# Grouped attention: DVE updates x before a pair of maxima and divides the heads after it; PE projects values and turns h before a pair of scores

**Profiler page.** The page is one execution under the profiler, slowest core; times in us unless marked ns, Lnnn a source line. Parts: engine busy times, 40 slices in busy tenths (PEclk is TensorE's granted clock), DMA queues, the critical chain, the costliest instruction groups (busy, mean ns, idle before and its releaser), DMA issues. The chain is left out here.

```text
span 1623.6 us, 30279 instructions
## 1 busy us (share of the span) xinstructions
PE 1517.9 (93%) x10358; PEld 1229.3 (76%) x10358; DVE 1040.8 (64%) x2417; ACT 898.9 (55%) x2473; POOL 723.1 (45%) x875
## 2 busy tenths in 40 slices
PE   5999979999999999899997899889999999978998
PEld 2666658888888888688874545479999999967886
DVE  4666657777777776454445777545666565568886
ACT  2554447777777777432226777556666666542222
POOL 3655625555555555222233333113444444447675
PEclk9999989999999999899999999999999999999999
DMA  6000020000000000000012000110000000000000
GB/s 237 2 2 1 2 91 3 4 3 4 3 4 3 5 3 3 22 1 1 1 47 84 1 1 2 35 61 8 8 7 8 1 8 4 2 1 14 12 16 14
DMA packets 15465, 29.57 MB, mean 18 GB/s; under 512 B 1489, under 2 KB 11986, under 8 KB 14546
## 3 DMA queue, kind: packets, MB, share of 16 engines
q1 hardware_dynamic: 15314, 27.63, 4.7%
HBM read 25.53 MB, written 2.10 MB: 17 GB/s over the span
## 5 line engine op out<-in xcount | busy, mean ns | idle before, releaser
L1334 POOL TENSOR_TENSOR weights_even<-weights_even,cross_reciprocal 128x512 f32<-128x512 f32 x64 | 66.5, 1040 | 213.2 <-DVE cross_reciprocal L1535 213.2
L896 POOL TENSOR_TENSOR weights_odd_early<-weights_odd_early,cross_reciprocal 128x512 f32<-128x512 f32 x64 | 66.6, 1041 | 198.9 <-DVE cross_reciprocal L1029 198.9
L1408 ACT ACTIVATE weights_even<-bank,cross_shift 128x128 f32<-128x128 f32 x256 | 90.5, 366 | 88.1 <-DVE cross_shift L1527 88.1
L1096 PEld LDWEIGHTS bank<-ident,weights_odd_early 128*128 128x128 f32 x768 | 94.1, 141 | 44.9 <-issue 32.9
L1096 PE MATMUL bank<-ident,weights_odd_early 128*128 128x128 f32 x768 | 115.6, 273 | 2.7 <-DVE weights_odd_early L1012 2.2
L938 ACT ACTIVATE weights_odd_early<-bank,cross_shift,cross_q_rms 128x128 f32<-128x128 f32 x256 | 113.5, 455 | 3.1 <-DVE cross_shift L1006 3.1
L1772 POOL TENSOR_TENSOR mlp_low_inner<-mlp_inner,mlp_high_inner 128x512 fp32r<-128x512 f32 x36 | 48.7, 1353 | 131.7 <-ACT mlp_high_inner L1814 131.7
L2267 DVE TENSOR_REDUCE grouped_maxima<-bank 128x4 bf16<-128x512 f32 x128 | 82.3, 685 | 36.2 <-PE bank L2349 28.5
L1525 DVE TENSOR_REDUCE cross_maxima<-bank 128x4 f32<-128x512 f32 x64 | 44.2, 690 | 89.2 <-PE bank L1648 89.2
L397 POOL TENSOR_TENSOR causal_masked_maxima<-causal_maxima,causal_constants 128x512 bf16<-128x512 bf16 x64 | 67.0, 1069 | 61.8 <-DVE causal_maxima L529 61.8
L1110 PE MATMUL bank<-high_weights,cross_high 128*128 128x512 f32 x192 | 86.8, 452 | 1.2 <-DVE cross_low L1038 1.2
(11 more groups left out here) (346 smaller groups left out, 5278.3 us busy)
## 6 DMA issues: line engine op xcount, KB each, us to landing
weights_odd_early<-in_weights SPq DMA_DIRECT2D x2, 3072.0 KB, 15.1
weights_even<-in_weights SPq DMA_DIRECT2D x2, 2560.0 KB, 12.8
weights_even<-in_weights SPq DMA_DIRECT2D x2, 1732.0 KB, 8.7
weights_odd_late<-in_weights SPq DMA_DIRECT2D x2, 1536.0 KB, 8.5
x<-in_x SPq DMA_DIRECT2D x4, 512.0 KB, 8.0
out<-mx_result SPq DMA_DIRECT2D x16, 128.0 KB, 1.7
weights_even<-in_weights SPq DMA_DIRECT2D x2, 512.0 KB, 5.9
cross_context<-in_context SPq DMA_DIRECT2D x16, 64.0 KB, 1.8
```

The costliest lines, as they stand in the source:

```text
L896: pool.tensor_tensor(probs[x], probs[x], reciprocal[x][:, :].unsqueeze(2).to_broadcast([P, PER, P]), ALU.mult).then_inc(probs_divided, 1)
L1096: last = pe.transpose(bank[:, j * P:(j + 1) * P], source, core.ident[:, :])
L1334: pool.tensor_tensor(probs[x], probs[x], reciprocal[x][:, :].unsqueeze(2).to_broadcast([P, JOBS, P]), ALU.mult).then_inc(probs_divided, 1)
L1408: last = act.activation(probs[x][:, j, :], bank_scores[x][:, j * P:(j + 1) * P], ACT.Exp, scale=SCALE, bias=shift[x][:, j:j + 1], accum_ou ...
```

**Old kernel.**

- median of 3 runs: 1626.88 us (1621.05 to 1630.47)
- the profiled execution's own time, and its span: 1625.42 us, 1623.6 us
- grouped attention, first to last pair of scores: 857.0 to 1033.8 us
- 930 to 960 us: PE, DVE, ACT, POOL busy: 27.38, 22.00, 22.62, 12.36 us
- granted TensorE clock from 870 to 1040 us: 1.00
- row maxima of one slot (DVE L2267): 685 ns
- reciprocal of the sums (DVE L2286), heads divided (DVE L2288): 358 ns, 425 ns
- x updated (DVE L2297): 413 ns

**Computes.**

```python
x = x + _L1_attn_ref(_layernorm(x), Wq, bq, Wk, bk, Wv, bv, Wo, bo)
def _L1_attn_ref(x, Wq, bq, Wk, bk, Wv, bv, Wo, bo):
    Q = (x @ Wq + bq)   # 32 heads of 8
    K = (x @ Wk + bk)   # 8 groups of 8
    V = (x @ Wv + bv)   # 8 groups of 8
    scores = jnp.einsum('bgmqd,bgkd->bgmqk', Qg, K) / jnp.sqrt(8)
    attn = softmax(scores, axis=-1)
    out = jnp.einsum('bgmqk,bgkd->bgmqd', attn, V)
    return out.reshape(B, S, 256) @ Wo + bo
```

**Patch.** On DVE, `update_x(t - 2)` moves from between the two pairs of maxima of chunk 0 to ahead of both, and `normalise_heads(t - 1)` moves from ahead of both to between them. On PE, `project_values(t + 1)`, with its two waits, moves from behind `weigh_values` to ahead of chunk 1's second pair of scores, and `turn_h(t + 2)`, with its waits, moves from behind chunk 0's second pair of scores to ahead of it. Nothing is added or removed.

```diff
@@ DVE, step
+                if batch_there(t - 2):
+                    update_x(t - 2)
+                if batch_there(t + 1):
+                    row_maxima(t + 1, 1 - s, 0, 0)
                 if batch_there(t - 1):
                     normalise_heads(t - 1)
-                if batch_there(t + 1):
-                    row_maxima(t + 1, 1 - s, 0, 0)
-                if batch_there(t - 2):
-                    update_x(t - 2)
                 if batch_there(t + 1):
                     row_maxima(t + 1, 1 - s, 0, 1)
                     spread_shifts(t + 1, 0)
@@ PE, step
                 if batch_there(t):
                     scores(t, s, 1, 0)
                     scores_transposed(t, s, 0)
-                    scores(t, s, 1, 1)
-                if batch_there(t - 1):
-                    weigh_values(t - 1, 1 - s, 1)
                 if batch_there(t + 1):
                     pe.wait_ge(q_ready, t + 2)
                     pe.wait_ge(k_ready, t + 2)
                     project_values(t + 1)
+                if batch_there(t):
+                    scores(t, s, 1, 1)
+                if batch_there(t - 1):
+                    weigh_values(t - 1, 1 - s, 1)
                 if batch_there(t):
                     turn_maxima(t, s, 1)
@@
                 if batch_there(t):
                     scores_transposed(t, s, 1)
                 if batch_there(t + 1):
-                    scores(t + 1, 1 - s, 0, 1)
                     pe.wait_ge(v_ready, t + 2)
                 if batch_there(t - 2):
                     pe.wait_ge(layer.x_updated, t - 1)
                 if batch_there(t + 2):
                     turn_h(t + 2)
+                if batch_there(t + 1):
+                    scores(t + 1, 1 - s, 0, 1)
```

**Predicted.** Grouped attention was taken as bound by PE and DVE in turn. A loss and a win of 0.15 us in each of 16 steps cancel; earlier ACT copies may bring a little, so 1626 us, between 1619 and 1632.

**Effect.** Run time stayed within half a per cent, down by 0.34%.

| | before | changed |
|---|---|---|
| median of 6 runs | 1627.78 us (1621.05 to 1630.48) | 1621.31 us (1620.42 to 1624.74) |
| ratio, changed to before | | 0.9966 (95%: 0.9952 to 0.9980) |
| profiled execution, and its span | 1625.42, 1623.6 us | 1620.64, 1618.9 us |

What follows compares the result with a forecast made beforehand.

Steps and rivals of the forecast that it cites:

- Chunk 1: PE's 0.40 us idle ahead of the second score pair: values fill it, scores start later, that half loses about 0.15 us.
- Chunk 0: DVE starts and ends at the same moments; only PE's lag at the turned maxima, 0.1 to 0.15 us, can be won.
- The faster case: Both PE waits at second pairs vanish without new ones: about 0.7 us saved per step, 1616 us; over 0.5% faster, chance 0.11.
- the sum: Over 16 steps of grouped attention: 0.15 us lost against 0.15 won in each, nothing, give or take 3 us.

**Why the prediction was near and its sum was not.**

The forecast was 1626 us, within 0.5% of before, from a gain and a loss of 0.15 us in each step that cancel. The time was 1621.31 us, inside the range of 1619 to 1632 us and inside 0.5%, but clearly faster: 0.34%, 5.5 us. A step takes each batch in two chunks, and each half of it ends where PE turns a chunk's row maxima; the halves' lengths are the distances between these turns. The exit is the time from the stage's last turned maxima to the next layer's first projection of queries.

- Chunk 1, said to lose about 0.15 us a step because PE's filled wait comes back ahead of the turned maxima: shown. With the values' projection moved alone, chunk 1 went from 5.67 to 5.79 us, the stage became 2.4 us longer and the kernel 0.18% slower.
- Chunk 0, said to win 0.1 to 0.15 us, because DVE starts at the same moment on the same work and PE would now wait for the heads: shown. It went from 5.61 to 5.45 us, and PE's new wait for the heads was 0.33 us. With this part alone it was 5.43 us.
- The faster case, that PE's waits ahead of both chunks' second pairs of scores vanish with no new one and each step saves 0.7 us, did not come: 13.5 us of PE's waits went and 9.4 us of new ones came. The steps together gained 0.2 us (174.76 to 174.58).
- The step that failed is the sum: it counted the sixteen repeated steps and nothing else. It left out how the stage drains, and TensorE's clock. That the forecast still lay within 0.5% is in part luck: the term left out was small, some 5 us of 1626, and no row behind the forecast bounded it.

The main cause of the measured gain is DVE's order in the last three steps of the stage, where x is updated ahead of dividing the heads, and the clock that goes with it. With that order alone put into the old kernel, it became 0.19% faster (95%: 0.08% to 0.30%). With the old order put back in those three steps alone, the changed kernel lost its gain: 1.0007 of the time before (0.9993 to 1.0020). In the first two profiles the exit took 34.1 us before and 31.2 us changed. By the timeline the order itself saves 0.3 us there, at the last turn of the heads, where PE's wait went from 1.31 us to 1.00. At the turn of the heads before it, what PE gains it waits again for ACT's exponentials (1.07 us before, 1.19 changed). The other 2.6 us are clock: with the old order the four matmuls of PE's last projection of heads took 1.97 us instead of 1.13 and the next layer's 64 matmuls of query and key weights 9.18 instead of 7.38, at a granted clock of 0.66 from 1045 to 1055 us instead of 1.00. Timed beside each other (12 and 35 runs), the two kernels had a mean clock of 0.983 changed and 0.980 before, and mean spans of 1620.4 and 1625.4 us. Runs of the kernel before alone differ by 5.4 us between a clock of 0.982 (1623.2 us) and 0.977 (1628.6 us), so that, as an estimate, 0.003 is worth about 3 of these 5 us. At the same clock of 0.982 the changed kernel's runs are still 1.8 us faster (1621.4 against 1623.2); the steps' 0.2 us and the 0.3 us in the exit account for 0.5 of them.

In the profiles, every kernel with the old order and no extra work on PE (four executions) took 34.1 to 34.7 us from the last turned maxima to the next layer's first projection, and every one with the new order (five) 31.2 to 32.8. The new order doesn't rule out the half clock: with the values' projection left in its old place the clock was 0.92 from 1045 to 1055 us, and the exit 32.8 us. Three of those four with the old order also lost time around the last layer: from the last output projection of the layer before it to the last result they took 192.9 us, all others about 190.2. No run shows whether that belongs to the order.

The Trainium skill (TensorE: Matmul & The Clock Gate, Part 1) says that the monitor behind the clock runs free of the kernel's start, so that the point at which the clock changes differs between runs. The runs are in line with it: one and the same program, the changed kernel, had mean clocks from 0.980 to 0.986. That is why a single trace of each kernel doesn't settle where the clock was won, and the repeated timings and the two kernels that swap three steps do.

What stays open: why this order holds the clock in most of the profiles. PE's idle time may be part of it: in the one profile of the old kernel with extra turns of a constant tile on PE in the drain, the exit ran at full clock. But there the clock fell for longer right behind, and the kernel took the same time (0.9998). Open too are some 1.3 us of the gain that show neither in the mean clock nor in these instructions. It is open as well whether the last three steps bring the whole 0.34% or only most of it: 0.19% alone and 0.34% for the whole change have overlapping intervals, the former was measured on another chip, and the steps' own 0.2 us don't fill the difference. Some of the clock's difference between the first two traces lies ahead of any changed instruction, and was not traced to a cause.

**What to carry to other kernels.**

A wait that is filled with other work is only won if the chain behind it doesn't start later: look at where the waiting engine waits next, as here at the turn of the maxima and at the heads. Cost the drain of a pipelined stage apart from its steady steps, and read the granted clock right behind it, since here 0.3 us less of idle TensorE there went with an exit that was 2.9 us shorter. And when a difference is under half a per cent, set the mean clocks of many runs side by side before giving the difference to the instructions.

**What the runs showed of the hardware.**

The order of two short DVE operations (0.41 us and 0.78 us) in the last three of the stage's twenty steps moved the whole kernel: put into the old kernel it made it 0.19% faster, and taken out of the changed kernel it undid the 0.34%. TensorE's mean clock over a kernel's runs was 0.982 to 0.984 with the new order there, and 0.979 to 0.981 with the old one. Eight runs at a clock of 0.977 took 5.4 us longer than thirteen of the same kernel at 0.982. With 25 extra turns on PE in the drain, the half clock that the kernel before has between 1045 and 1055 us came behind 1065 us instead and lasted longer there, and nothing was won in sum: the mean clock of both profiles is 0.981.
